# Mixer rounds of an attention and spectral-mixer kernel: spectra products and inverse products moved to other places in the round

**Profile.** How to read it: one execution, slowest core, us unless ns; L and a number is a source line. 1 busy time by engine, 2 the same in 40 slices (tenths; PEclk the granted TensorE clock), 3 DMA queues, 4 the chain that set the end, 5 groups by cost and what they waited for, 6 DMA issues and landing times. The chain is left out here.

```text
span 3734.8 us, 140635 instructions
## 1 busy us (share of the span) xinstructions
PE 2884.0 (77%) x47950; PEld 1848.5 (49%) x47950; DVE 2251.5 (60%) x3740; ACT 2167.8 (58%) x4972; POOL 1164.1 (31%) x3712
## 2 busy tenths in 40 slices
PE   4506888888888888888888888888885479999955
PEld 1203555545455554555455455545553147777845
DVE  3236677678767777777776786677663343333322
ACT  1104777877777777778677777777885133333300
POOL 1012445345434534544453454444441000000000
PEclk9999998998998999899899989989897677877777
DMA  2332544554454455445445544544322866777779
GB/s 74 115 90 72 150 124 106 142 149 100 119 152 121 106 147 143 102 122 152 116 109 143 141 105 119 150 118 106 78 40 51 172 220 146 153 144 149 151 211 291
DMA packets 829339, 485.43 MB, mean 130 GB/s; under 512 B 571591, under 2 KB 808520, under 8 KB 823528
## 3 DMA queue, kind: packets, MB, share of 16 engines
q1 hardware_dynamic: 766032, 410.50, 44.5%
q10 hardware_dynamic: 62720, 67.46, 6.9%
HBM read 264.57 MB, written 209.19 MB: 127 GB/s over the span
## 5 line engine op out<-in xcount | busy, mean ns | idle before, releaser
L539 POOL COPY Ksel<-Kexp 96x128 int32 x3136 | 916.6, 333 | 1107.6 <-PE ps L1159 1023.7
L896 DVE TENSOR_REDUCE Mx<-ps 128x2 f32<-128x512 f32 x1568 | 1036.1, 681 | 253.7 <-PE ps L1141 248.7
L745 ACT ACTIVATE Pr<-ps 128x1024 f32<-128x1024 f32 x784 | 800.6, 1021 | 492.9 <-PE ps L1159 458.8
L665 ACT ACTIVATE Vsel<-Vpx 64x72 f32 x3136 | 815.5, 260 | 95.5 <-DMA Vpx<-v_dram 26.4
L1141 PE MATMUL ps<-Ksel,Qbd 96*128 96x256 bf16 x3136 | 638.8, 287 | 82.4 <-DVE Mx L896 70.9
L1177 PE MATMUL ps<-Pr,Vsel 128*9 128x64 f32 x25088 | 526.8, 227 | 68.3 <-ACT O L673 35.0
L1159 PEld LDWEIGHTS ps<-Qbd,Ksel 99*128 99x128 bf16 x6272 | 435.1, 101 | 168.8 <-issue 152.3
L1177 PEld LDWEIGHTS ps<-Pr,Vsel 128*9 128x9 f32 x25088 | 383.2, 93 | 257.7 <-issue 256.4
L1159 PE MATMUL ps<-Qbd,Ksel 99*128 99x128 bf16 x6272 | 506.7, 226 | 3.8 <-DMA Qbd<-MT 3.2
L1141 PEld LDWEIGHTS ps<-Ksel,Qbd 96*128 96x128 bf16 x3136 | 209.0, 99 | 380.0 <-issue 303.0
L885 DVE SCALAR_TENSOR_TENSOR XT<-VH,taps,XT 128x448 f32<-128x448 f32 x448 | 317.0, 707 | 30.5 <-DVE XT L885 1.0
(11 more groups left out here) (164 smaller groups left out, 3294.3 us busy)
## 6 DMA issues: line engine op xcount, KB each, us to landing
q_dram<-Pq SPq DMA_DIRECT2D x336, 112.0 KB, 2.1
k_dram<-Pk SPq DMA_DIRECT2D x336, 112.0 KB
Kexp<-k_dram ACTq DMA_DIRECT2D x112, 336.0 KB, 4.1
Qbd<-q_dram SPq DMA_DIRECT2D x224, 168.0 KB, 3.3
Vpx<-v_dram ACTq DMA_DIRECT2D x224, 126.0 KB, 3.5
s_dram<-S SPq DMA_DIRECT2D x8, 2048.0 KB, 13.5
Sin<-s_dram SPq DMA_DIRECT2D x64, 256.0 KB, 5.2
z_dram<-Zs SPq DMA_DIRECT2D x128, 128.0 KB, 2.4
```

The lines of the kernel that those rows point to most:

```text
L539: nc.gpsimd.tensor_copy(dst[:, w, :, k, :], src[:, :, bass.ds(win[k] * (PX // 2), PX // 2)])\
L665: nc.scalar.activation(Vsel[par][half, w, k // 2], Vpx[b][half, bass.ds(win[k], 1)], ACT.Copy).then_inc(v_gathered, 1)
L745: nc.scalar.activation(Pr[k][:].rearrange("q c p h x -> q (c p h x)"), ps[:, ST0 + 2 * k:ST0 + 2 * k + 2, :].rearrange("q a b -> q (a b)") ...
L896: nc.vector.tensor_reduce(Mx[u % 2][:, 2 * half:2 * half + 2, w], ps[:, half, :].rearrange("q (p k) -> q p k", p=2), AX.X, ALU.max).then_i ...
```

**Timings so far.**

- median of three runs: 3736.75 us (3732.72 to 3745.78)
- profiled execution: 3736.57 us, span 3734.8 us
- mean granted TensorE clock: 0.892 of full
- mixer rounds: first Vh copy at 3050.1 us, last at 3533.4 us
- TensorE in 3030 to 3555 us: busy 473.85 of 525 us, granted clock 0.77
- VectorE, ScalarE there: busy 183.52 and 158.31 us
- DMA engines there: busy share 0.69

**Computes.**

```python
def _stu_conv(phi, u, n):                       # n = 4096
    Vf = jnp.fft.rfft(phi, n=n, axis=0)         # filter spectra
    Uf_p = jnp.fft.rfft(u, n=n, axis=1)         # forward transform of the tokens
    ...
    U_plus = jnp.fft.irfft(Vf[None, :, :, None] * Uf_p[:, :, None, :], n=n, axis=1)[:, :sl]
    ...
def _compute_spectral(u, sigma, phi, Mpp, Mpm):
    U_plus, U_minus = _stu_conv(phi, u, PADDED_SL)
    s = sigma ** SIGMA_POW
    out = jnp.einsum('btkd,k,kde->bte', U_plus, s, Mpp)
    out = out + jnp.einsum('btkd,k,kde->bte', U_minus, s, Mpm)
    return out
```

**Change tried.** The spectra of round p+1 are computed between the coefficients and the forward transform of round p, and are copied to Vh right behind the last coefficients. Round 0's spectra come ahead of the first round. The inverse of round p-1 is computed between the forward transform of round p and the products with Gs, where it waits first for the copy of Vh. The copies on ScalarE and VectorE follow in the same order. On the DMA queue of SyncE, Sf and Fv are loaded a round earlier, and the load of Sin and Fw comes ahead of the store of Ys and the load of Iv.

```diff
@@ -1683,24 +1683,27 @@
                 load_inverse(0)
                 sp.wait_ge(v_mm, 1)
                 load_sf(1)
+                sp.wait_ge(v_mm, 2)
+                load_sf(2)
                 sp.wait_ge(uh_mm, 8)
                 load_in(1)
                 turn(0)
 
-                def step(p, last):
-                    if not last:
-                        hold(sp, "sp", v_mm, p + 1)
-                        load_sf(p + 1)
+                def step(p, left):
+                    if left > 1:
+                        hold(sp, "sp", v_mm, p + 2)
+                        load_sf(p + 2)
+                    if left > 0:
+                        hold(sp, "sp", uh_mm, p * 8 + 8)
+                        load_in(p + 1)
                     store_inverse(p - 1)
                     load_inverse(p)
-                    if not last:
-                        hold(sp, "sp", uh_mm, p * 8 + 8)
-                        load_in(p + 1)
                     turn(p)
 
-                with sp.Fori(1, PAIRS - 1) as p:
-                    step(p, False)
-                step(PAIRS - 1, True)
+                with sp.Fori(1, PAIRS - 2) as p:
+                    step(p, 2)
+                step(PAIRS - 2, 1)
+                step(PAIRS - 1, 0)
                 store_inverse(PAIRS - 1)
                 for k in range(2):
                     sp.wait_ge(y_stored[k], PAIRS * 32 + 16)
@@ -1741,18 +1744,24 @@
 
                 act.wait_ge(b_init, 1)
 
-                def step(p, first):
+                def copy_v(p):
                     hold(act, "act", v_mm, p + 1)
                     copy(Vh[0:KAP].rearrange("k a h x -> k (a h x)"), ps[0:KAP, I_BANK, 0:256]).then_inc(v_sb, 1)
+
+                def step(p, first, last):
                     copy_g(act, "act", copy, g_act, 0, p)
+                    if not last:
+                        copy_v(p + 1)
+                    copy_uh(act, "act", copy, uh_act, 0, p)
                     if not first:
                         copy_inverse(act, "act", copy, i_act, 0, p - 1)
-                    copy_uh(act, "act", copy, uh_act, 0, p)
                     copy_z(act, "act", copy, z_act, 0, p)
 
-                step(0, True)
-                with act.Fori(1, PAIRS) as p:
-                    step(p, False)
+                copy_v(0)
+                step(0, True, False)
+                with act.Fori(1, PAIRS - 1) as p:
+                    step(p, False, False)
+                step(PAIRS - 1, False, True)
                 copy_inverse(act, "act", copy, i_act, 0, PAIRS - 1)
 
             @block.vector
@@ -1766,19 +1775,25 @@
                                                  (y_stored[0], 16), (y_stored[1], 16), (b_init, 1)]):
                     nc.vector.memset(nil[:, n:n + 1], 0.0).then_inc(s, credit)
 
-                def step(p, first):
+                def copy_v(p):
                     hold(dve, "dve", v_mm, p + 1)
                     copy(Vh[C:C + KAP].rearrange("k a h x -> k (a h x)"), ps[C:C + KAP, I_BANK, 0:256]).then_inc(v_sb, 1)
+
+                def step(p, first, last):
                     copy_g(dve, "dve", copy, g_dve, 1, p)
+                    if not last:
+                        copy_v(p + 1)
+                    copy_uh(dve, "dve", copy, uh_dve, 1, p)
                     if not first:
                         copy_inverse(dve, "dve", copy, i_dve, 1, p - 1)
-                    copy_uh(dve, "dve", copy, uh_dve, 1, p)
                     copy_z(dve, "dve", copy, z_dve, 1, p)
 
                 dve.wait_ge(b_init, 1)
-                step(0, True)
-                with dve.Fori(1, PAIRS) as p:
-                    step(p, False)
+                copy_v(0)
+                step(0, True, False)
+                with dve.Fori(1, PAIRS - 1) as p:
+                    step(p, False, False)
+                step(PAIRS - 1, False, True)
                 copy_inverse(dve, "dve", copy, i_dve, 1, PAIRS - 1)
 
             @block.tensor
@@ -1786,7 +1801,16 @@
                 mm = nc.tensor.matmul
                 pe.wait_ge(b_init, 1)
 
-                def inverse(p):
+                def spectra(p):
+                    hold(pe, "pe", sf_loaded, p * 48 + 48)
+                    for k in range(2):
+                        mm(ps[0:KAP, I_BANK, 128 * k:128 * k + 128], Sf[:, k, :], Fv[:, k, :], start=True, stop=True)
+                        last = mm(ps[C:C + KAP, I_BANK, 128 * k:128 * k + 128], Sf[:, k, :], Fv[:, k, :],
+                                  start=True, stop=True)
+                    last.then_inc(v_mm, 1)
+
+                def inverse(p, spread):
+                    hold(pe, "pe", v_sb, spread)
                     hold(pe, "pe", iv_loaded, p * 16 + 16)
                     for k in range(2):
                         hold(pe, "pe", z_loaded[k], p * 16 + 16)
@@ -1795,15 +1819,7 @@
                             mm(ps[:, I_BANK + h, :], Iv[:, k, :], Zr[k][:, 8 * h:8 * h + 8, :].rearrange("x b e -> x (b e)"),
                                start=True, stop=True).then_inc(i_mm, 1)
 
-                def step(p, first):
-                    hold(pe, "pe", sf_loaded, p * 48 + 48)
-                    if not first:
-                        hold(pe, "pe", i_act, p * 2 - 1)
-                    for k in range(2):
-                        mm(ps[0:KAP, I_BANK, 128 * k:128 * k + 128], Sf[:, k, :], Fv[:, k, :], start=True, stop=True)
-                        last = mm(ps[C:C + KAP, I_BANK, 128 * k:128 * k + 128], Sf[:, k, :], Fv[:, k, :],
-                                  start=True, stop=True)
-                    last.then_inc(v_mm, 1)
+                def step(p, first, last_step):
                     hold(pe, "pe", v_sb, p * 2 + 2)
                     for n in range(8):
                         hold(pe, "pe", g_act, p * 8 + (n + 1))
@@ -1816,8 +1832,10 @@
                                               Vh[rows, :, h, :], start=True, stop=True)
                                 if e == 3:
                                     last.then_inc(g_mm, 1)
-                    if not first:
-                        inverse(p - 1)
+                    if not last_step:
+                        if not first:
+                            hold(pe, "pe", i_act, p * 2 - 1)
+                        spectra(p + 1)
 
                     hold(pe, "pe", g_act, p * 8 + 10)
                     hold(pe, "pe", g_dve, p * 8 + 10)
@@ -1833,6 +1851,8 @@
                             last = mm(ps[C:2 * C, bank, col:col + 128], Sin[:, k, b * C:b * C + C], Fw[:, k, 2 * NB:4 * NB],
                                       start=True, stop=True)
                         last.then_inc(uh_mm, 1)
+                    if not first:
+                        inverse(p - 1, p * 2 + (2 if last_step else 4))
                     for k in range(2):
                         hold(pe, "pe", uh_act, p * 4 + (2 * k + 2))
                         hold(pe, "pe", uh_dve, p * 4 + (2 * k + 2))
@@ -1847,10 +1867,12 @@
                                               start=True, stop=True)
                             last.then_inc(z_mm, 1)
 
-                step(0, True)
-                with pe.Fori(1, PAIRS) as p:
-                    step(p, False)
-                inverse(PAIRS - 1)
+                spectra(0)
+                step(0, True, False)
+                with pe.Fori(1, PAIRS - 1) as p:
+                    step(p, False, False)
+                step(PAIRS - 1, False, True)
+                inverse(PAIRS - 1, PAIRS * 2)
 
         filters.close()
```

**Predicted.** The prediction took TensorE as busy nearly throughout the sixteen mixer rounds, some 32 us each, the only place the change acts. Its terms, -17 - 5 + 9 + 2.5, about -11 us, gave 3725 us, range 3706 to 3740.

**Outcome.** The kernel now needs 1.6% less time.

The changed kernel takes 3672.34 us (median of four runs, 3666.69 to 3682.03) against 3734.73 us of the kernel before in runs beside it: ratio 0.984, 95% interval 0.980 to 0.987, so 47 to 74 us less. The profiled execution took 3674.97 us, its span is 3673.1 us.

A forecast was written before the change was run, and what follows sets the result against it.

The forecast's parts named there:

- The wait for Vh goes, 15 times 1.12 us, about 17 us.: Between filter spectra and coefficients in the mixer rounds: 15 of 16 waits for the copy of Vh go, about 17 us less.
- Two of three waits for Zr go, about 5 us.: Ahead of the inverse: a whole forward transform more for the reload of Zr removes two of three waits, about 5 us.
- The low clock behind the coefficients moves from the inverse to the spectra and the forward transform, an even exchange: Behind the coefficients: the inverse shrinks from 6.05 us towards 3.7, the forward transform grows by about as much.
- 0.4 us a round for the spectra: The four spectra products behind the coefficients take twice about 0.11 us each at the low clock, +0.4 us a round.
- The forward transform waits for the last copy of the coefficients, 0.2 us a round.: Behind the coefficients: without the inverse as cover, the spectra hide most of the last evacuation, 0.2 us a round remain.
- The stores of Ys move ahead of the last turn, 2 to 3 us.: At the end: stores of Ys, 3.74 us of issue, move in front of the last round's exposed turn, +2 to 3 us.
- Without the gap some coefficients could run at 1.00, worth a few us.: In the coefficients: the gap ahead may have hastened the clock's fall; without it some run at 1.00, a few us less.
- the 11 us forecast: Over the whole kernel: the sum of the predicted gains and costs, -17 - 5 + 9 + 2.5, about -11 us.

**Why the prediction was wrong.**

Predicted were 3725 us, 3706 to 3740; measured were 3672.3 us.

**The main cause of the gain is TensorE's clock.** Before, TensorE stood idle 1.12 us in each round while Vh was copied, right ahead of the coefficient products. In 14 of 16 rounds the coefficients then ran mostly at the low clock (0.50, 1.2 GHz), and so did the first part of the inverse behind them. One such round: the first products, behind their wait, still at 1.00 (2.4 GHz), then 0.50, although TensorE is busy throughout.

```profile
3308.06 1.98 PE L1815 MATMUL mps<-Vh,Mbd 35*64 35x128 f32 x64 [1.12 <-DVE Vh L1771]
...
3308.06:3310.20 2.14, 1.98 (x65) 1.77 (x65) 0.69 (x1) 0.65 (x2) 0.00 (x0) 1.00 1.30 174
3310.20:3321.00 10.80, 10.80 (x193) 10.47 (x194) 4.25 (x7) 3.72 (x7) 0.00 (x0) 0.50 0.95 217
```

A round's coefficients are copied out in eight parts on each of two engines. From the start of the first copy to that of the last it is 11.1 to 12.0 us in those 14 rounds (slow coefficients) and 7.3 us at the full clock (fast coefficients). In rounds 3 to 14 (of 0 to 15), from the start of one stage on TensorE to the start of the next, the coefficients with the wait for Zr behind them took 12.40 us on average before and 8.32 after, the inverse 5.86 and 4.19, the spectra with the wait behind them 1.76 and 1.35, the forward transform 7.14 and 7.14, the products with Gs 4.75 and 4.86. So of the 6.05 us by which a round became shorter, 4.1 came in the coefficients and 1.7 in the inverse; of the 4.1, 0.43 are the two waits for Zr that went. The wait of 1.12 us gave 0.4 net, because the forward transform now waits 0.72 us. The mean clock over 300 us of rounds rose from 0.78 to 1.00. With a wait of 1.4 us put back ahead of the coefficients of the changed kernel, and nothing else, it took 3731.6 us, as the kernel before. With five useless products put into the old wait of the old kernel it took 3707.6 us, 29 us less.

**Both moves were needed, and neither is worth its half.** The spectra alone moved gave 3728.6 us (-0.3%), the inverse alone 3745.7 us (+0.2%), both 3672.3 us (-1.6%). The spectra close the idle stretch ahead of the coefficients. But fast coefficients end before Zr is back from DRAM, TensorE waits 3.65 us on average for it in every round, and the clock falls in that wait: 0.61 over the wait and the start of the inverse in one round, 0.53 in the rest of it. The inverse moved behind the forward transform has that time covered. Moved alone, it leaves the first stretch, and 10 of 16 rounds had slow coefficients. So it is not idle time as such that slows the coefficients: with the spectra alone moved TensorE idles 3.65 us a round ahead of the inverse, and with both moved 0.5 us ahead of the coefficients and 0.72 us behind them, and either time the copies of the coefficients span 7.3 or 7.4 us from round 2 on.

Step by step:

- *The wait for Vh goes, 15 times 1.12 us, about 17 us.* Right: it is left once, 1.0 us. But most of it came back as the forward transform's wait, below.
- *Two of three waits for Zr go, about 5 us.* Right in size, and misread. Those two waits, 2.42 and 2.74 us, lay in the only two rounds of the kernel before whose coefficients ran at the full clock throughout, right behind these coefficients. They were not stray DMA delays; they were the price of fast coefficients, and they said what would happen if all were fast. The prediction did not look at which rounds they fell in.
- *The low clock behind the coefficients moves from the inverse to the spectra and the forward transform, an even exchange, plus 0.4 us a round for the spectra.* This is the step that failed. It took the low clock as given and only asked who pays. It was not given: in rounds 3 to 14 of the changed kernel there is no low clock to hand on, the forward transform takes 7.1 us at 1.00, as before, and the inverse 4.2. The forecast had nothing for this; it measured 4.1 us a round in the coefficients (0.4 of it the waits for Zr) and 1.7 us in the inverse. The 0.4 us for the spectra did not come either.
- *The forward transform waits for the last copy of the coefficients, 0.2 us a round.* Mis-sized: 0.72 us a round, 10.5 us in 14 rounds with the last one's 1.18. The 0.2 us holds for the low clock: with the wait of 1.4 us put back, this wait is 0.7 us in the rounds with fast coefficients and 0.2 to 0.3 us in most of the others. At the full clock the spectra cover less of the copy.
- *The stores of Ys move ahead of the last turn, 2 to 3 us.* Not refuted. From the first copy of the last coefficients to the end of the last inverse's copies it is 43.3 us after and 44.8 before, and the copies of the coefficients span 3.9 us less; so the rest took 2.3 us more. The issue of the last turn's stores takes 6.7 us and took 5.1. How much of the 2.3 us is due to the stores of Ys was not tested.
- *Without the gap some coefficients could run at 1.00, worth a few us.* The right mechanism, named last and priced at a few us. A price was in the trace. Coefficients whose copies span 7.3 us instead of some 11.7 save 4.4 us a round, 13 rounds of which are 57 us. With the 11 us forecast, 3736.75 us would have come down to about 3669 us, as a case of its own in the range; the range ended at 3706. That this lands at the measured time is partly luck: the sum leaves out the faster inverse, 1.7 us a round, and the late start of the rounds.

The Trainium skill, TensorE: Matmul & The Clock Gate, section "HAM oscillation — how this bites in real kernels", describes the pattern in which a wait between bursts of products drops the clock again and each burst starts slow. The traces here agree in kind: 0.50 in the coefficients behind a wait of 1.12 us, 0.53 in most of the inverse behind a wait of 3.24 us, 1.00 in the changed kernel. The first of these waits is much shorter than the waits of about 3 to 5 us in that section's example, so a wait that the page would pass over does cost the clock here, and the measurement decides.

**What to carry to other kernels.**

Where the granted clock of a stage is well under 1.00 while TensorE is nearly always busy, look at what TensorE does just before the clock falls, round by round; the rounds in which it does not fall give the price of the fall. A short wait ahead of thin products (here 35 of 128 rows) can cost several times its own length, and it can be tested cheaply by filling it with products that nobody reads, or by putting one back. Closing it speeds up the stage and uncovers the next latency that the slow stage had hidden, so give that its cover in the same step.

**What the hardware showed.**

- TensorE busy all the time did not always bring the clock back: in one slow round it was busy 10.80 of 10.80 us in the coefficients (products with 35 rows) at 0.50, while the same products at 1.00 kept 1.00 in the changed kernel from round 3 on. Nor do they always hold the clock down: in round 2 of the changed kernel it was 0.50 as they began, at 3135.64 us, and 1.00 from 3136.8 us on, with TensorE busy all that time. In most rounds, which of the two held went with what came right before the coefficients: an idle stretch put there made most rounds slow, products put into it made them fast.
- After an idle stretch the clock does not always fall in the coefficients. In the kernel before they were fast in 2 of 16 rounds, with the inverse alone moved in 6, with the wait put back in 3, and from the third round on the idle stretch of a kernel was the same in fast and slow rounds, 1.12 to 1.17 us in the first two and 1.29 to 1.42 in the third. What picks the round was not tested.
- The first two rounds of the changed kernel still had slow coefficients. Those of the first round came behind a wait of 13.3 us. Those of the second came although the clock had been up: the first part of the products with Gs ran at 1.00, then TensorE stood idle 2.6 us among these products, still at 1.00, and the coefficients that followed had 0.51. The three windows:

```profile
3091.50:3095.10 3.60, 3.59 (x205) 3.39 (x202) 1.38 (x2) 0.69 (x2) 0.00 (x0) 1.00 0.59 118
3095.10:3097.60 2.50, 0.00 (x0) 0.00 (x0) 0.00 (x0) 0.51 (x1) 0.00 (x0) 1.00 1.19 146
3099.00:3113.00 14.00, 13.99 (x256) 13.69 (x256) 5.46 (x8) 4.23 (x8) 0.00 (x0) 0.51 0.80 174
```
